# Attention's q and k parts stored and loaded by head group, and the later stages' constants loaded behind the second span's maxima

### What does this kernel compute?

```python
q = (x @ wq.T).reshape(b, s, NH, HD).transpose(0, 2, 1, 3)          # 16 heads of 16, s = 1024
k = (x @ wk_a.T @ wk_b.T).reshape(b, s, NH, HD).transpose(0, 2, 1, 3)
v = (x @ wv_a.T @ wv_b.T).reshape(b, s, NH, HD).transpose(0, 2, 1, 3)
q = _apply_decoupled_rope(q, cosf, sinf, DROPE)
k = _apply_decoupled_rope(k, cosf, sinf, DROPE)
scores = jnp.einsum('bhqd,bhkd->bhqk', q, k) / np.float32(np.sqrt(HD))
attn = jax.nn.softmax(scores, axis=-1)
out = jnp.einsum('bhqk,bhkd->bhqd', attn, v)
...
x = x + _L0_attn_a_ref(_layernorm(x, axis=-1), ...)
x = x + _L0_ffn_ref(_layernorm(x, axis=-1), ...)
x = x + _L0_attn_b_ref(_layernorm(x, axis=-1), ...)   # the scan
x = x + _L0_ffn_ref(_layernorm(x, axis=-1), ...)
```

### Which lines change?

The main parts of the first q and k blocks are stored in two halves, by head group, and the first two heads of group 0 are loaded ahead with a semaphore of their own. The parts of group 1 and the rests follow. The stores of the second q and k blocks, which stood ahead of the first maxima, stand behind them. The loads of the later stages' constants, which stood ahead of all of this, stand behind the second span's maxima. GpSimd's first low part waits for the second mid part.

```diff
+        first_loaded = st.sem("first_loaded")
...
+        ALL, FRONT, BACK = slice(0, GH), slice(0, GH // 2), slice(GH // 2, GH)
...
-            const.load(sp, w, const_loaded)
-
-            def store_part(n, slot, stored):
+
+            def store_part(n, slot, stored, groups=2, first=0):
...
-                sp.dma_start(qk_parts[n % 2, n // 2 * NH // 2:(n // 2 + 1) * NH // 2, slot, :, :], parts[:, n, part, :])\
-                    .then_inc(stored, 16)
+                heads = slice(n // 2 * NH // 2 + first * GH, n // 2 * NH // 2 + (first + groups) * GH)
+                sp.dma_start(qk_parts[n % 2, heads, slot, :, :],
+                             parts[first * GH * HD:(first + groups) * GH * HD, n, part, :]).then_inc(stored, 16)
...
-            def load_k_main(g):
+            def load_k_main(g, heads=ALL, loaded=None):
...
-            for f in range(CB):
-                nq, nk = both = (2 * f, 2 * f + 1)
-                for n, slot in ((nq, 0), (nk, 0), (nk, 2), (nq, 1), (nk, 1)):
-                    store_part(n, slot, main_stored[n])
-                if f > 0:
-                    max_rows(0)
-                sp.wait_ge(main_stored[nq], 32)
-                load_q_main(both[0])
-                sp.wait_ge(main_stored[nk], 48)
-                load_k_main(both[0])
-                for n, slot in ((nq, 3), (nq, 2), (nk, 3)):
-                    store_part(n, slot, rest_stored[n])
-                load_q_main(both[1])
-                load_k_main(both[1])
+            MAINS = lambda nq, nk: ((nq, 0), (nk, 0), (nk, 2), (nq, 1), (nk, 1))
+            RESTS = lambda nq, nk: ((nq, 3), (nq, 2), (nk, 3))
+
+            def load_rests(nq, nk):
                 sp.wait_ge(rest_stored[nq], 32)
                 sp.wait_ge(rest_stored[nk], 16)
-                for g in both:
+                for g in (nq, nk):
                     load_q_rest(g)
                     load_k_rest(g)
+
+            for n, slot in MAINS(0, 1):
+                store_part(n, slot, main_stored[n], 1, 0)
+            sp.wait_ge(main_stored[0], 32)
+            load_q_main(0, FRONT, first_loaded)
+            sp.wait_ge(main_stored[1], 48)
+            load_k_main(0, FRONT, first_loaded)
+            load_q_main(0, BACK)
+            load_k_main(0, BACK)
+            for n, slot in MAINS(0, 1):
+                store_part(n, slot, main_stored[n], 1, 1)
+            for n, slot in RESTS(0, 1):
+                store_part(n, slot, rest_stored[n])
+            sp.wait_ge(main_stored[0], 64)
+            load_q_main(1)
+            sp.wait_ge(main_stored[1], 96)
+            load_k_main(1)
+            load_rests(0, 1)
+
+            max_rows(0)
+            for n, slot in MAINS(2, 3):
+                store_part(n, slot, main_stored[n])
+            sp.wait_ge(main_stored[2], 32)
+            load_q_main(2)
+            sp.wait_ge(main_stored[3], 48)
+            load_k_main(2)
+            for n, slot in RESTS(2, 3):
+                store_part(n, slot, rest_stored[n])
+            load_q_main(3)
+            load_k_main(3)
+            load_rests(2, 3)
             max_rows(1)
+            const.load(sp, w, const_loaded)
...
-                pool.wait_ge(mid_ready, n + 1)
+                pool.wait_ge(mid_ready, max(n + 1, 2))
...
-                if c == 0:
+                if m == 0:
+                    pe.wait_ge(first_loaded, KM_LOADS + QM_LOADS)
+                if c == (2 * HT if j == 0 else 0):
                     pe.wait_ge(main_loaded[g], KM_LOADS + QM_LOADS * (half_of(j) + 1))
```

More of the change, by code:

```diff
@@ L310, in store_part, with load_rows @@
                 sp.wait_ge(ready, count)
-                sp.dma_start(qk_parts[n % 2, n // 2 * NH // 2:(n // 2 + 1) * NH // 2, slot, :, :], parts[:, n, part, :])\
-                    .then_inc(stored, 16)
-            def load_rows(tile, at, which, runs, g, cols, loaded):
+                heads = slice(n // 2 * NH // 2 + first * GH, n // 2 * NH // 2 + (first + groups) * GH)
+                sp.dma_start(qk_parts[n % 2, heads, slot, :, :],
+                             parts[first * GH * HD:(first + groups) * GH * HD, n, part, :]).then_inc(stored, 16)
+            def load_rows(tile, at, which, runs, g, cols, loaded, heads=ALL):
                 for first, count in runs:
-                    sp.dma_start(tile[at:at + count * HD, :, :],
-                                 qk_parts[which, g * GH:(g + 1) * GH, first:first + count, :, cols]
+                    sp.dma_start(tile[at:at + count * HD, heads, :],
+                                 qk_parts[which, g * GH + heads.start:g * GH + heads.stop, first:first + count, :, cols]
                                  .rearrange("h a d t -> (a d) h t")).then_inc(loaded, 16)
                     at += count * HD
-            def load_k_main(g):
+            def load_k_main(g, heads=ALL, loaded=None):
                 for at, cols in ((0, KEYS[0]), (MAIN, KEYS[1])):
-                    load_rows(k[:, g, :, cols], at, 1, K_MAIN, g, cols, main_loaded[g])
+                    load_rows(k[:, g, :, cols], at, 1, K_MAIN, g, cols, loaded or main_loaded[g], heads)
             def load_k_rest(g):
@@ L328, in load_k_rest, with load_q_main @@
                     load_rows(k[:, g, :, cols], at, 1, K_REST, g, cols, rest_loaded[g])
-            def load_q_main(j):
+            def load_q_main(j, heads=ALL, loaded=None):
                 g, cols = group_of(j), KEYS[half_of(j)]
-                load_rows(q_lo[g], 0, 0, Q_MAIN, g, cols, main_loaded[g])
-                load_rows(q_hi[:, g, :, :], MAIN, 0, Q_MAIN, g, cols, main_loaded[g])
+                load_rows(q_lo[g], 0, 0, Q_MAIN, g, cols, loaded or main_loaded[g], heads)
+                load_rows(q_hi[:, g, :, :], MAIN, 0, Q_MAIN, g, cols, loaded or main_loaded[g], heads)
             def load_q_rest(j):
```

### What did one profiled run look like?

The page is one execution under the profiler, slowest core; times in us unless marked ns, Lnnn a source line. Parts: engine busy times, 40 slices in busy tenths (PEclk is TensorE's granted clock), DMA queues, the critical chain, the costliest instruction groups (busy, mean ns, idle before and its releaser), DMA issues. The chain is left out here.

```text
span 546.4 us, 7135 instructions; the slowest of 8 cores (541.7 to 546.4 us)
## 1 busy us (share of the span) xinstructions
PE 439.6 (80%) x2294; PEld 182.5 (33%) x2308; DVE 441.6 (81%) x529; ACT 372.9 (68%) x746; POOL 238.9 (44%) x232
## 2 busy tenths in 40 slices
PE   1924888999999999989859778786787879787686
PEld 1500222222222222217343334443343335443343
DVE  4558988888898886138775879899999999999576
ACT  1410076778778878960717899999999998886052
POOL 3050100001210300001410588798898999998341
PEclk9985699999999999999989998798978989999799
DMA  8558285311303001000000853421340340000002
GB/s 180 145 164 216 104 174 119 78 48 36 77 5 81 12 12 21 19 4 0 0 1 22 144 127 78 96 81 29 74 91 20 78 96 1 1 2 1 0 0 77
DMA packets 31465, 34.33 MB, mean 63 GB/s; under 512 B 8196, under 2 KB 21749, under 8 KB 31429
## 3 DMA queue, kind: packets, MB, share of 16 engines
q1 hardware_dynamic: 31429, 33.89, 26.2%
HBM read 23.96 MB, written 7.50 MB: 58 GB/s over the span
## 5 line engine op out<-in xcount | busy, mean ns | idle before, releaser
L519 DVE TENSOR_REDUCE attn_maxima<-attn_p 128x1 f32<-128x1024 f32 x128 | 149.9, 1218 | 25.9 <-PE attn_p L686 24.0
L605 ACT ACTIVATE attn_probs<-attn_p 128x512 f32<-128x512 f32 x256 | 132.3, 623 | 31.5 <-PE attn_p L698 17.3
L1134 POOL TENSOR_TENSOR scan_hc<-scan_h,scan_cq 128x512 f32<-128x512 f32 x96 | 121.5, 1286 | 18.5 <-DVE scan_h L1208 12.0
L1544 PE MATMUL scan_in<-const_ident,scan_inT 128*128 128x128 f32 x512 | 86.3, 298 | 38.0 <-DVE scan_h L1208 31.3
L1375 ACT ACTIVATE scan_decay<-scan_dtq,const_a 128x512 f32<-128x512 f32 x120 | 85.9, 716 | 11.6 <-DVE scan_h L1208 10.8
L1544 PEld LDWEIGHTS scan_in<-const_ident,scan_inT 128*128 128x128 f32 x512 | 59.7, 150 | 99.2 <-DVE scan_h L1208 65.4
L1208 DVE TENSOR_TENSOR_SCAN scan_h<-scan_decay,scan_carry,scan_in 128x512 f32<-128x512 f32 x64 | 77.9, 1266 | 0.0
L1208 DVE TENSOR_TENSOR_SCAN scan_h<-scan_decay,scan_in 128x512 f32<-128x512 f32 x64 | 75.4, 1207 | 2.0 <-PE scan_in L1544 2.0
L684 PE MATMUL attn_p<-attn_k,attn_q_lo 64*128 64x512 bf16 x128 | 53.1, 416 | 22.5 <-DMA attn_k<-qk_parts 12.2
L712 PE MATMUL attn_p<-attn_probs,attn_v 128*32 128x512 f32 x512 | 68.2, 604 | 0.9 <-ACT attn_probs L605 0.8
L1126 POOL TENSOR_TENSOR scan_inT<-scan_dtxT,scan_bT 128x1024 f32<-128x1024 f32 (+1 forms) x38 | 61.2, 1613 | 15.5 <-ACT scan_bT L1342 14.1
(11 more groups left out here) (191 smaller groups left out, 590.3 us busy)
## 6 DMA issues: line engine op xcount, KB each, us to landing
scan_dtq<-dt_rows SPq DMA_DIRECT2D x32, 256.0 KB, 5.2
qk_parts<-attn_parts SPq DMA_DIRECT2D x16, 256.0 KB
attn_q_lo<-qk_parts SPq DMA_DIRECT2D x24, 128.0 KB, 3.3
attn_q_hi<-qk_parts SPq DMA_DIRECT2D x24, 128.0 KB, 4.2
attn_k<-qk_parts SPq DMA_DIRECT2D x24, 128.0 KB, 6.0
dt_rows<-scan_dt SPq DMA_DIRECT2D x8, 256.0 KB, 2.4
scan_cq<-c_rows SPq DMA_DIRECT2D x8, 192.0 KB, 6.9
const_x<-x SPq DMA_DIRECT2D x2, 512.0 KB, 6.4
```

The lines of the kernel that those rows point to most:

```text
L519: nc.vector.tensor_reduce(maxima[i][:, c:c + 1], psM[m % 2][:, :], AX.X, ALU.max, negate=True)\
L605: nc.scalar.activation(probs[s % 2][:, h, :], psT[BANK[GH * s + h]], ACT.Exp, scale=SCALE)\
L1134: nc.gpsimd.tensor_tensor(hc[n % NHC][:, :], h[:, n % NH, :], cq[:, quad_of(n), span_of(chunk_of(n))], ALU.mult).then_inc(pool_weighed, 1)
L1544: tr = nc.tensor.transpose(bank(psI, n % NI)[:, t * P:(t + 1) * P], inT[:, m % 2, t, member, :, :].rearrange("p s c -> p (s c)"), const.id ...
```

### How fast was the old version?

| | us |
|---|---|
| measured, median of 3 runs | 550.86 (549.25 to 551.81) |
| the profiled execution's own time | 548.19 |
| its span, slowest core (core 6) | 546.4 |
| TensorE busy | 439.6 (80%) |
| VectorE busy | 441.6 (81%) |
| ScalarE busy | 372.9 (68%) |
| GpSimd busy | 238.9 (44%) |
| mean granted TensorE clock, by core | 0.889 to 0.934 |

### Faster or slower?

New time over old: 1.0221, so slower.

The change made the kernel slower: 562.99 us (562.78 to 564.37, 4 runs) against 551.34 us (549.25 to 552.55, 4 runs), a ratio of 1.0221 with a 95% interval of 1.0184 to 1.0257, which is 12.2 us. The eight cores' spans were 541.7 to 546.4 us before and are 553.1 to 561.0 us after. A loss in microseconds is worked out from the ratio, whose excess over 1 is multiplied by 551.34 us.

What follows compares the result with a forecast made beforehand. Bounds: TensorE's wait for the first k loads, VectorE's pace in the score units, late maxima. Constants put span 2 9 us late; 2 to 3 us come off, leaving 6 to 7 us slower: 557.5 us, range 548 to 565.

Steps and rivals of the forecast that it cites:

- The direction: Whole kernel: slower by over 0.5%, chance 0.72; within 0.5% 0.13, faster by over 0.5% 0.15.
- The constants: SP queue ahead of the third maxima: 19.0 us of constant issues there start span 2 near 124.8 us, 9 us late.
- most favourable case: Second maxima leave near 80 us, constants issue in about 15; 4 plus another 4 to 5 us go: 548 us.
- The second maxima: Before span 1: moved stores use up the early gain; second maxima leave near 85 us, span 1 starts near 93.
- The early loads: At the front: half-size stores and loads take 4 to 5 us off the score units' start at 42.85 us.

### Why was the prediction right in its direction and half in size?

The prediction forecast 557.5 us, 6.6 us more than the 550.86 known then; measured were 562.99 against 551.34, 12.2 us by the ratio.

The main cause: all of attention's transfers go through one queue in program order, and its idle time lay in front of the first projections (where the constants were issued) and in front of the first maxima. The change took work out of the first idle stretch, filled the second with the doubled number of stores at the front, and put the five stores of the second blocks behind it, so that the row maxima, which the second pass needs before it can start a span, came through this queue late: TensorE waited 7.6 us for them ahead of span 1 and 3.0 us ahead of span 2 on the slowest core. The second maxima were ready at 88.03 us there and left at 94.27; before, they were ready at 85.11 and left at 85.14. With all three parts (the front stored and loaded in halves, the second blocks' stores behind the first maxima, the constants behind the second maxima) the medians of the cores show span 0's output 10.8 us later (94.7 to 105.5) and attention's end 13.4 us later (240.5 to 253.9); the measured loss is 12.2 us.

The direction was right for a reason that holds, the constants ahead of the third maxima, but that is less than half of the loss. The other two parts were netted to nothing in the prediction, and each alone costs about 7 us (spans of 553.0 and 552.9 us against 545.9 on cores of like clock). That 562.99 us lies inside the range to 565 is owed to the width of the range.

**The constants, right.** The prediction said that their issues, 19.0 us long, would stand ahead of the third maxima, with 7.8 us of other issues between, and hold span 2. With the constants moved alone the kernel lost 5.0 us (1.0091, 1.0052 to 1.0130); they took 15.1 us of queue there, the third maxima, ready at 107.90 us, left at 115.69, and TensorE waited 5.11 us for them on the slowest core. The term was too large by the 4 us that the constants issue faster on an idle queue, which the prediction allowed for in part, with 2 to 3 us. Its most favourable case had these 15 us, though from 0.47 us for each of the 24 loads, which is 11.3; half of them took 0.60. That case also took 8 to 9 us off a delay of 9 and came to 548 us, where its own numbers give 551 to 552. With the constants put back in the full change the time was 560.2 us against 563.0; whether they cost less there, where span 1 is already late, than the 5.0 us alone is not clear of the noise.

**The second maxima, wrong.** The prediction said that the moved stores would just use up what the early loads gained, so that the second maxima would leave near 85 us and span 1 start near 93 us. This is the step that failed. The prediction's own figures spoke against it: 3.56 us of issues and 3 to 4 us to land, some 7 us, against 4 to 5 us gained. The second maxima left at 94.27 us and span 1 started at 102.30 on the slowest core. With the constants put back, so that only the front and the stores differed from the kernel before, the loss was still 8.2 us (1.0149). What was overlooked is SP's idle time in the kernel before: it had issued the five stores by 54.08 us and then stood 9.2 us until the first maxima, so the stores and their landing cost nothing. Moved behind the maxima they cost about 5 us of issue (68.01 to 72.97) and 3.7 us of waiting until 76.63, with nothing to hide behind. With the stores moved alone, SP idled 12.3 us ahead of the first maxima and span 1 then waited 7.72 us.

**The early loads, half right.** The prediction gave them 4 to 5 us; the medians show 3.6 us (41.9 to 38.3). But the stores of half the size hardly finished sooner: the first load left at 33.69 us against 34.58. Most of the gain came from the loads of half the size: from the last of those that the first unit needs to that unit it took 2.0 us (issued by 37.31, start at 39.34) against 4.6 (38.24, 42.85). And the other half had to be paid: the eight stores behind the first loads took 9.93 us to issue, the k rows of group 1 came late (the last was issued by 55.98 us against 45.81), and TensorE waited 5.54 us for them, until 63.35 us. No step of the prediction had this wait. With the split front alone, the first maxima then landed late too, and span 0 waited 4.92 us for them and started at 76.00 us against 69.56.

**Why a half store is no faster.** In the three microseconds from 30 to 33 us, on core 0 of the kernel before and then of the kernel after (columns: length, PE, PEld, DVE, ACT, POOL, granted clock, DMA share, GB/s):

```profile
30.00:33.00 3.00, 0.00 (x0) 0.00 (x0) 2.96 (x3) 0.00 (x0) 2.12 (x1) 1.00 0.51 187
```

```profile
30.00:33.00 3.00, 0.00 (x0) 0.00 (x0) 2.64 (x3) 1.02 (x1) 2.37 (x3) 0.87 0.25 96
```

The whole stores of the kernel before keep 0.51 of the 16 DMA engines busy and move 187 GB/s; the half stores keep 0.25 busy and move 96 GB/s (0.24 to 0.26 on cores 1, 3 and 5, against 0.51 to 0.52). Half the bytes at half the rate take the same time, and there are twice as many of them. The Trainium skill, DMA: Bandwidth & Descriptors, section "Why a DMA increments its semaphore by 16 and not by 1", says that a transfer is spread over the largest number of engines up to 16 that divides the outermost dimension (the slowest whose size isn't 1) of both sides. The DRAM side of these stores has the heads outermost, eight in a whole store and four in a half; 8 and 4 of 16 engines are shares of 0.50 and 0.25, and the trace agrees. That an outermost dimension of 8 or more for the half stores would mend it was not tried.

**The clock.** A long wait cost more than its length. After the 7.55 us wait ahead of span 1 the granted clock was 0.50, 1.2 GHz, over the next 6 us: from the first exponential to the output copy took 107.30 - 102.92 = 4.38 us, where the kernel before took 96.11 - 93.69 = 2.42. That is 2.0 us for this wait. Behind the 5.11 us wait for the constants alone the clock was 0.50 too, and the same stretch took 125.88 - 121.51 = 4.37 us. The Trainium skill, TensorE: Matmul & The Clock Gate, section "Part 1: The HAM clock gate", has the engine drop to 1.2 GHz when it idles and return to 2.4 GHz when busy, and the trace agrees: 0.50 behind the wait, 0.99 from 108 to 125 us. The prediction had no term for it.

**What doesn't add.** Taking only the split front out of the full change gave 563.6 us in two executions (1.0201, 1.0120 to 1.0283), and taking only the moved stores out gave 562.4 us (1.0180, 1.0126 to 1.0234), against 563.0 for all of it (1.0221, 1.0184 to 1.0257). The intervals overlap, so which of these two parts costs more is open; without the constants 8.2 us were left. With either part alone the output of span 0 was copied 9.2 to 9.3 us late (103.9 and 104.0 against 94.7 us), each in its own way: the stores by a queue that comes late to the second maxima, the split front by a late group 1 and late first maxima, so that span 0 starts late and at the low clock, with no wait left for the second maxima. In the full change, which has both, the same copy is 10.8 us late and not 18.5. That the two delays lie on one path and so largely cover each other is read from the waits and not shown by a run.

### What carries over to other kernels?

When one queue issues everything in order, list its idle times before moving an issue: work in an idle stretch is free, and the same work behind a transfer that the next stage waits for is paid in full. A new, earlier start is worth only what the following waits leave of it; follow the queue down to the next two transfers that gate a stage. Before a store is cut in two, read the DMA share while it runs: halves that run on half the engines finish no sooner.

### What did the runs show of the hardware?

- A store of 64 partitions with four heads outermost in DRAM ran at a DMA share of 0.25 and 96 GB/s; one of 128 partitions with eight heads ran at 0.51 and 187 GB/s.
- Issues on SP stretch when transfers queue up: the eight stores at 41.12 us took 9.93 us to issue, the last one alone, of 256 KB, 2.44, while the five stores of half that size from 25.67 us on took 0.50 to 0.61 each.
- The loads of half the size at the front landed 2.1 to 2.3 us after their issue in the median (64 KB each), those of 128 KB in the kernel before 3.4 to 4.9 us.
- The 24 constant loads took 19.0 us of queue beside other transfers at the front and 15.1 to 15.6 us later.
- Four small stores of maxima were seen to land only 9.7 us after their issue (64.08 to 73.82 us) when five stores of 256 KB had just been issued ahead of them; in the kernel before they took 3.3 us (63.32 to 66.66).
